# Queries and keys of two pairs in one set of three-term float32r products, in an audio transformer block

**Profile.** How to read it: one execution, slowest core, us unless ns; L and a number is a source line. 1 busy time by engine, 2 the same in 40 slices (tenths; PEclk the granted TensorE clock), 3 DMA queues, 4 the chain that set the end, 5 groups by cost and what they waited for, 6 DMA issues and landing times.

```text
span 364.6 us, 9388 instructions
## 1 busy us (share of the span) xinstructions
PE 316.6 (87%) x3086; PEld 255.6 (70%) x3086; DVE 270.8 (74%) x882; ACT 190.4 (52%) x578; POOL 150.8 (41%) x302
## 2 busy tenths in 40 slices
PE   4337799999999999999999999999999999998752
PEld 1326578777777777888777777777788877776541
DVE  2322577888888888888888888888888888887754
ACT  1004555555556556666555555665666655555421
POOL 6033344444444444444444444444444444432121
PEclk9999999999999999999999999999999999999975
DMA  6930111122111111121112222111211111222100
GB/s 131 219 119 10 27 22 24 35 38 37 36 23 33 32 35 33 36 36 35 35 33 38 38 36 36 19 33 34 36 35 35 35 36 34 37 36 37 24 14 30
DMA packets 61616, 15.06 MB, mean 41 GB/s; under 512 B 55552, under 2 KB 61184, under 8 KB 61440
## 3 DMA queue, kind: packets, MB, share of 16 engines
q1 hardware_dynamic: 61568, 14.46, 20.7%
HBM read 4.28 MB, written 4.19 MB: 23 GB/s over the span
## 4 chain that ended last, share of the span: by engine, by line
PE 37%; DVE 31%; POOL 13%; issue 9%; DMA 5%; SPq 3%; ACT 1%; DVEq 0%; POOLq 0%
PE ps_qk L768 15%; PE ps_p L736 13%; POOL rstd L348 9%; DVE xn L642 6%; DMA qkvb<-in_L_attn_b_qkv 4%; DVE stat L565 4%; DVE h L563 4%; PE ps_t L760 4%; POOL veps L346 3%; DVE stat L637 3%; DVE h L633 3%; DVE mv L557 3%; PE ps_s L782 2%; PE ps_o L811 2%; DVE ghit L624 2%
## 5 line engine op out<-in xcount | busy, mean ns | idle before, releaser
L346 POOL TENSOR_TENSOR veps<-mv,eps 128x1 f32<-128x1 f32 x64 | 13.2, 206 | 140.1 <-DVE mv L557 140.1
L768 PE MATMUL ps_qk<-xnT,wqkv 128*128 128x128 f32 x512 | 64.4, 280 | 1.7 <-ACT xnT L475 1.7
L768 PEld LDWEIGHTS ps_qk<-xnT,wqkv 128*128 128x128 f32 x512 | 61.5, 196 | 2.4 <-ACT xnT L475 2.2
L475 ACT COPY xnT<-ps_t 128x256 f32<-128x256 f32 x32 | 11.9, 373 | 92.7 <-PE ps_t L760 92.7
L782 PE MATMUL ps_s<-kdiag,qk 128*64 128x472 f32 x256 | 57.7, 572 | 2.3 <-DMA kdiag<-qk 2.3
L419 ACT ACTIVATE prob<-shifted 128x472 f32<-128x472 f32 x64 | 35.2, 597 | 38.3 <-DVE shifted L609 38.3
L442 ACT ACTIVATE qk<-ps_qk,qkvb 128x128 f32<-128x128 f32 x128 | 39.9, 368 | 6.4 <-PE ps_qk L768 6.4
L383 POOL TENSOR_TENSOR y<-y_raw,expb 128x256 f32<-128x256 f32 x32 | 23.3, 728 | 41.4 <-ACT y_raw L457 41.4
L760 PEld LDWEIGHTS ps_t<-ident,xn 128*128 128x128 f32 x64 | 6.8, 145 | 46.7 <-DVE xn L642 36.8
L609 DVE TENSOR_TENSOR shifted<-ps_s,top 128x472 f32<-128x472 f32 x64 | 38.3, 640 | 0.0
L348 POOL TENSOR_TENSOR rstd<-veps,half_exp 128x1 f32<-128x1 f32 x64 | 36.2, 566 | 5.0
(11 more groups left out here) (93 smaller groups left out, 691.6 us busy)
## 6 DMA issues: line engine op xcount, KB each, us to landing
kdiag<-qk SPq DMA_DIRECT2D x256, 14.8 KB, 1.9
out<-res SPq DMA_DIRECT2D x32, 128.0 KB, 2.0
vdiag<-v SPq DMA_DIRECT2D x64, 32.0 KB, 2.2
xT<-in_x SPq DMA_DIRECT2D x2, 960.0 KB, 12.2
wqkv<-in_L_attn_W_qkv SPq DMA_DIRECT2D x1, 768.0 KB, 13.9
wtok<-in_L_tok_W SPq DMA_DIRECT2D x1, 256.0 KB, 2.9
wout<-in_L_attn_W_out SPq DMA_DIRECT2D x1, 256.0 KB, 12.9
wffn<-in_L_ffn_w_expert SPq DMA_DIRECT2D x1, 256.0 KB, 12.5
```

Of the source, the lines that this page charges most:

```text
L768: last = nc.tensor.matmul(ps_qk[:, m, :], wqkv[:, c, P * m:P * m + P], xnT[u.par][:, c, :], start=(c == 0), stop=(c == KC - 1))
```

**Starting point.**

| what | before |
|---|---|
| median of 3 runs | 365.88 us (364.72 to 367.21) |
| profiled execution, its time | 366.34 us |
| its span in the profile | 364.6 us |
| TensorE matmul busy | 316.6 us (87%) |
| VectorE busy | 270.8 us (74%) |
| ScalarE busy | 190.4 us (52%) |
| GpSimd busy | 150.8 us (41%) |
| TensorE busy from 200 to 250 us | 47.64 us |
| VectorE busy from 200 to 250 us | 41.38 us |
| VectorE waits for the second norm's deviation, 100 to 300 us | 18.7 us, 20 times |
| TensorE waits for the normalized tokens, 100 to 300 us | 9.3 us, 20 times |

**Task.**

```python
h = frames(x) * window @ W_tok + b_tok
n = layernorm(h)
q, k, v = split(n @ W_qkv + b_qkv)           # 16 heads of 16
p = softmax(q @ k.T)                          # in each signal and head
h = h + (p / sqrt(256)) @ v @ W_out + b_out
n = layernorm(h)
expert = argmax(n @ w_gate)                   # 8 experts, 100 places each
h = h + gate * (kept in a place) * (n @ w_expert + b_expert)
```

**Patch.** The queries and keys of pairs u and u+1 (u even) are computed together, with the 256 token columns of both as the moving operand: the keys in the even step, the queries in the odd one. Each output chunk of 128 features is six float32r matmuls. The weights for it are split into a high and a low part once, at the start, by VectorE. The high and low parts of the normalized tokens hold two pairs, so normalization, transpose and tokens run one step further ahead, and there is one step more in all. The tiles of queries and keys and of the block-diagonal keys hold two pairs; the eight spreading DMAs run once for two pairs.

```diff
-FIRST_STEP, LAST_STEP = -4, PAIRS + 2
+FIRST_STEP, LAST_STEP = -5, PAIRS + 2
...
+        wqk_high, wqk_low = [sb(f"wqk_{part}", [P, KC, 2 * HID], F32R) for part in ("high", "low")]
...
-        qk = [sb(f"qk{j}", [P, 2 * KC, P]) for j in range(2)]
-        kdiag = [sb(f"kdiag{j}", [P, KC * 2, HG, TOK]) for j in range(2)]
+        qk = [sb(f"qk{j}", [P, 2 * KC, 2, P]) for j in range(2)]
+        kdiag = [sb(f"kdiag{j}", [P, KC * 4, HG, TOK]) for j in range(2)]
...
             def evacuate_qk(u, chunks, ready):
                 for m in chunks:
-                    nc.scalar.activation(qk[u.par][:, m, :], ps_qk[:, m, :], ACT.Identity, bias=qkb[:, m:m + 1]).then_inc(ready, 1)
+                    nc.scalar.activation(qk[u.quad][:, m, :, :].rearrange("f u q -> f (u q)"), ps_qk[:, m % KC, :], ACT.Identity,
+                                         bias=qkb[:, m:m + 1]).then_inc(ready, 1)
...
             def transposed_xn(u):
                 after(act, xnT_done, u)
-                after(act, qk_done, u - 2)
+                after(act, v_done, u - 3 - u.par)
+                nc.scalar.copy(xnT_high[u.quad][:, :, u.par, :], ps_t[:, 0:HID].rearrange("f (c q) -> f c q", c=KC)).then_inc(xnT_high_ready, 1)
                 after(act, xnT_low_ready, u - 2)
                 nc.scalar.copy(xnT[u.par][:], ps_t[:, 0:HID]).then_inc(xnT_ready, 1)
-                after(act, v_done, u - 2)
-                nc.scalar.copy(xnT_high[u.par][:], ps_t[:, 0:HID]).then_inc(xnT_high_ready, 1)
...
-                if t.n == -3:
+                if t.n == -4:
+                    split(s_w_qkv, 2 * 16, wqkv[:, :, 0:2 * HID], wqk_high, wqk_low, s_wqk_split)
                     value_bias()
...
-            def queries_keys(u):
-                after(pe, xnT_ready, u)
-                after_latest(pe, (carry_ready, u - 5, 1), (q_ready, u - 1, KC))
-                for m in range(2 * KC):
-                    for c in range(KC):
-                        last = nc.tensor.matmul(ps_qk[:, m, :], wqkv[:, c, P * m:P * m + P], xnT[u.par][:, c, :], start=(c == 0), stop=(c == KC - 1))
-                last.then_inc(qk_done, 1)
+            def project_quad(u, first, done):
+                terms = [(xnT_high, wqk_high), (xnT_high, wqk_low), (xnT_low, wqk_high)]
+                for m in range(KC):
+                    for k, (a, w) in enumerate(terms):
+                        if m == 0 and u.n == 0:
+                            pe.wait_ge(s_wqk_split, 1 + k % 2)
+                        if m == 0 and k == 2:
+                            after(pe, xnT_low_ready, u + 1)
+                        for c in range(KC):
+                            last = nc.tensor.matmul(ps_qk[:, m, :], w[:, c, P * (first + m):P * (first + m + 1)],
+                                                    a[u.quad][:, c, :, :].rearrange("f u q -> f (u q)"),
+                                                    start=(k == 0 and c == 0), stop=(k == 2 and c == KC - 1))
+                last.then_inc(done, 1)
+
+            def keys(u):
+                after(pe, xnT_high_ready, u + 1)
+                after(pe, carry_ready, u - 5)
+                after_quad(pe, q_ready, u - 2, KC)
+                project_quad(u, KC, k_done)
+
+            def queries(u):
+                after(pe, carry_ready, u - 4)
+                after_quad(pe, k_ready, u, KC)
+                project_quad(u, 0, q_done)
...
-                if (t + 2).exists():
-                    transpose_xn(t + 2)
+                if (t + 3).exists():
+                    transpose_xn(t + 3)
...
-                if (t + 2).exists():
-                    queries_keys(t + 2)
+                if (t + 2).exists() and t.par == 0:
+                    keys(t + 2)
+                if (t + 1).exists() and t.par == 1:
+                    queries(t + 1)
...
-                if (t + 3).exists() and not (t.n == -2):
-                    tokens(t + 3)
+                if (t + 4).exists() and not (t.n == -3):
+                    tokens(t + 4)
```

More of the change, by code:

```diff
@@ L37, in __init__ @@
         self.half = n // 2
+        self.quad = n // 2 % 2
     def exists(self):
@@ L70, in after_latest, with after_quad, after_pair_dma, after_quad_dma @@
             return
-def after_dma(eng, sems, pair, count):
+def after_quad(eng, sem, pair, each):
+    if pair.exists():
+        eng.wait_ge(sem, (pair.half + 1) * each)
+def after_pair_dma(eng, sems, pair, count):
     if pair.exists():
         eng.wait_ge(sems[pair.par], (pair.half + 1) * 16 * count)
+def after_quad_dma(eng, sems, pair, count):
+    if pair.exists():
+        eng.wait_ge(sems[pair.quad], (pair.half // 2 + 1) * 16 * count)
 def audio_tower(nc, x, tok_w, tok_b, w_qkv, b_qkv, w_out, b_out, w_gate, w_expert, b_expert,
@@ L122, in audio_tower @@
         xnT = [sb(f"xnT{j}", [P, KC, P]) for j in range(2)]
-        xnT_high = [sb(f"xnT_high{j}", [P, KC, P], F32R) for j in range(2)]
-        xnT_low = [sb(f"xnT_low{j}", [P, KC, P], F32R) for j in range(2)]
+        xnT_high = [sb(f"xnT_high{j}", [P, KC, 2, P], F32R) for j in range(2)]
+        xnT_low = [sb(f"xnT_low{j}", [P, KC, 2, P], F32R) for j in range(2)]
         v = [sb(f"v{j}", [P, HP, 2, HD]) for j in range(2)]
-        qk = [sb(f"qk{j}", [P, 2 * KC, P]) for j in range(2)]
-        kdiag = [sb(f"kdiag{j}", [P, KC * 2, HG, TOK]) for j in range(2)]
+        qk = [sb(f"qk{j}", [P, 2 * KC, 2, P]) for j in range(2)]
+        kdiag = [sb(f"kdiag{j}", [P, KC * 4, HG, TOK]) for j in range(2)]
         vdiag = [sb(f"vdiag{j}", [P, 2, HP, VW]) for j in range(2)]
@@ L167, in audio_tower @@
         ps_pT = ps("ps_pT", [P, HP, P])
-        ps_qk = ps("ps_qk", [P, 2 * KC, P])
+        ps_qk = ps("ps_qk", [P, KC, 2 * P])
         ps_t = ps("ps_t", [P, 512])
@@ L189, in audio_tower @@
         s_wv_split = sem("s_wv_split")
+        s_wqk_split = sem("s_wqk_split")
         s_wout_split = sem("s_wout_split")
@@ L200, in audio_tower @@
         xnT_done = sem("xnT_done")
-        qk_done = sem("qk_done")
+        k_done = sem("k_done")
+        q_done = sem("q_done")
         v_done = sem("v_done")
@@ L287, in spread_k @@
             def spread_k(u):
-                after(sp, k_ready, u, KC)
+                after_quad(sp, k_ready, u, KC)
                 for hh in range(HG):
                     rows = slice(HD * hh, HD * hh + HD)
-                    src = qk[u.par][rows, KC:2 * KC, :].rearrange("p c (b n) -> p (c b) n", b=2)[:, :, 0:TOK]
-                    sp.dma_start(kdiag[u.par][rows, :, hh, :], src).then_inc(s_kdiag[u.par], 16)
+                    src = qk[u.quad][rows, KC:2 * KC, :, :].rearrange("p c u (b n) -> p (c u b) n", b=2)[:, :, 0:TOK]
+                    sp.dma_start(kdiag[u.quad][rows, :, hh, :], src).then_inc(s_kdiag[u.quad], 16)
             def spread_v(u):
@@ L357, in split_xn @@
             def split_xn(u):
-                after(pool, xnT_high_ready, u)
-                after(pool, v_done, u - 2)
-                nc.gpsimd.tensor_tensor(xnT_low[u.par][:], xnT[u.par][:], xnT_high[u.par][:].bitcast(F32), ALU.subtract).then_inc(xnT_low_ready, 1)
+                after(pool, xnT_ready, u)
+                after(pool, v_done, u - 3 - u.par)
+                nc.gpsimd.tensor_tensor(xnT_low[u.quad][:, :, u.par, :], xnT[u.par][:], xnT_high[u.quad][:, :, u.par, :].bitcast(F32),
+                                        ALU.subtract).then_inc(xnT_low_ready, 1)
             def split_value_weights():
@@ L387, in step @@
                     expert_bias(t - 2)
-                if (t + 2).exists():
-                    split_xn(t + 2)
+                if (t + 3).exists():
+                    split_xn(t + 3)
                 if (t - 1).exists():
                     inverse_deviation(1, t - 1)
+                if (t + 4).exists():
+                    inverse_deviation(0, t + 4)
                 if (t + 3).exists():
[L393 to L398, removed]
+                    attention_residual(t + 3)
+                if (t + 5).exists() and not (t.n == -4):
                     split_samples(t + 5)
+                if t.n == -5:
+                    split_samples(t + 6)
                     split_value_weights()
@@ L423, in values @@
                 after(act, v_ready, u - 2, 2)
-                after_dma(act, s_vdiag, u - 2, 2)
+                after_pair_dma(act, s_vdiag, u - 2, 2)
                 nc.scalar.copy(v[u.par][:].rearrange("k p r d -> k (p r d)"), ps_t[:, 0:HID]).then_inc(v_copied, 1)
@@ L441, in evacuate_qk @@
                 for m in chunks:
-                    nc.scalar.activation(qk[u.par][:, m, :], ps_qk[:, m, :], ACT.Identity, bias=qkb[:, m:m + 1]).then_inc(ready, 1)
+                    nc.scalar.activation(qk[u.quad][:, m, :, :].rearrange("f u q -> f (u q)"), ps_qk[:, m % KC, :], ACT.Identity,
+                                         bias=qkb[:, m:m + 1]).then_inc(ready, 1)
             def keys(u):
-                after(act, qk_done, u)
-                after_dma(act, s_kdiag, u - 2, HG)
```

(74 more changed lines are left out.)

**After the run.** The kernel now needs 6.2% more time.

The kernel became slower: 387.8 us median of 4 runs (386.2 to 388.08) against 365.3 us for the kernel before (4 runs), a ratio of 1.062 with a 95% interval of 1.0589 to 1.0651. Neither the forecast of 362 us nor its range of 356 to 368 us held.

The account below looks back on a forecast made before the run. The prediction took the steady step as bound by TensorE and VectorE handing it back and forth, VectorE with hardly any slack. It summed 365.9 - 6 (steps) + 3 (filling) - 1 (end) = 362 us, range 356 to 368 us.

Parts of the forecast that it names:

- Twelve products of 256 columns take 1.46 us a step, 0.33 us less than before: TensorE, steady step: 12 float32r products replace eight float32 ones; about 1.46 us, as six took 0.73 us; 0.33 us less.
- VectorE can follow by 0.1 to 0.2 us a step, so 6 us in all: VectorE's residual, steady step: 0.1 us earlier if its small operation must end first, 0.2 us if overlapping; 6 us over some 30 steps.
- the step further ahead: Token work one step earlier: no shorter wait for normalized tokens, since tokens, statistics and transpose move together; no gain counted.
- The filling costs 3 us, and 1 us comes back at the end: Filling: first keys need pair 1, weights are split, 3 us later; end: one more step without VectorE token work, about 1 us back.
- Slower, at 370 us, would come from VectorE's queue and the longer filling: Strongest way to slower: VectorE's queue sets the step, no gain there, filling costs 4 us; chance 0.14 of slower by over 1%.

**Why the prediction was wrong.**

The main cause of the slowdown: the keys of two pairs need the low part of the newer pair in the very step in which that pair is transposed, and GpSimd made that part only behind its expert bias. TensorE stood still for 1.25 us in 14 of the 16 steps with keys and for 0.36 us in one more at the start (17.9 us in all), with the projection and VectorE's residual behind it. With the keys' low part left out of the products, and nothing else changed, the kernel took 366.2 us instead of 387.8 us; with all the work done but GpSimd's split placed ahead of its bias it took 372.4 us.

- **Twelve products of 256 columns take 1.46 us a step, 0.33 us less than before.** Right where they run unbroken: the groups of two start 0.24 us apart, which is 1.44 us for six groups.
- **VectorE can follow by 0.1 to 0.2 us a step, so 6 us in all.** The size was right once the wait was out of the way: with the keys' low part left out, steady steps took 9.6 to 9.7 us from scores to scores, against 9.84 to 9.90 us before, which is some 0.2 us a step. With all the work done and the split ahead of the bias, about half of it was there (19.5 against 19.7 us for a pair of steps). In the kernel as changed only the steps with queries had it, at about 9.5 us, and the steps with keys took about 11.2 us.
- **The step that failed: the sum counted what the products cost and not when their operands come.** The prediction took the row of products as free to start, and said of the step further ahead only that it would not shorten the wait for the normalized tokens. But the diff has a wait in it, for the low part of pair u+1, and that part is made in the same step. In the kernel before, the low part was made at the same late place, behind the same bias, and was first read a step later by the values; the trace lists nobody that waited for it. The change gave an operation that had been off the path a reader in the same step. GpSimd's timeline of the kernel before had the price:

```profile
206.78 0.73 POOL L383 TENSOR_TENSOR y<-y_raw,expb 128x256 f32<-128x256 f32 x1 [0.92 <-ACT y_raw L457]
207.47 0.72 POOL L360 TENSOR_TENSOR xnT_low<-xnT,xnT_high 128x256 fp32r<-128x256 f32 x1
```

The bias waited 0.92 us and ran 0.73 us, and the split of 0.72 us behind it ended at 208.19 us, while the products of that step ran from 206.34 us on.

- **The filling costs 3 us, and 1 us comes back at the end.** The end gave back 0.8 us. The filling was mis-sized: the first scores came 5.7 us later. The loads had even landed earlier in that execution (the chain's wait for them ended at 19.95 instead of 21.15 us), so that from there on the way to the first scores took 23.5 us instead of 16.5 us, 7 us more. The first keys had to wait for pair 1 (4.2 us of the later start). The first queries read pairs 0 and 1 alone, but in TensorE's order they stand behind the transpose of pair 2, which waited 2.93 us for its normalized tokens. With the split ahead of the bias and the token products moved early in the filling (371.5 against 372.4 us without that move), that second wait was gone, but the keys started later and the spreading DMAs of the keys ended the wait in its place. Queries ahead of that transpose were not tried.
- **Slower, at 370 us, would come from VectorE's queue and the longer filling.** This was the wrong road to slower: VectorE's queue did yield 0.2 us a step once the wait was gone, and the loss came through GpSimd, an engine that was busy 41% of the time and stood in no term of the sum.

With the wait taken away by leaving out the keys' low part, what is left adds up: the filling was 6.9 us longer than before (first scores at 44.62 us), and from the first to the last scores the kernel took 297.3 us instead of 302.3 us. The two nearly cancel: that kernel was 0.3% slower than the one before. With all the work done and the split ahead of the bias, the first scores came 7.5 us later than before, and from the first to the last scores it took 301.2 us: that kernel, at 372.4 us, is slower because of its filling. Which part of the filling could be won back with all work done stays open; only one other place for the tokens was tried.

**What to carry to other kernels.**

For each new reader of a buffer, find in the timeline when its last operand is written in the same step, on the engine's own queue, and not only how long the reader takes; an operation that nobody waited for may be late without anyone seeing it. A queue runs in its order, so an operation with ready inputs still stands behind a neighbour that waits: here the swap of two lines on an engine that was 40% busy was worth 15 us. The Trainium skill, "Perfetto Trace Analysis", Optimization Strategy, says to look for the gaps on the engine and for the instruction that ends them; here the gap of 1.25 us and its releaser named GpSimd's split at once.

**What the runs showed of the hardware.**

In the profiled execution of the kernel with the split ahead of the bias and the tokens early, TensorE's granted clock was low through much of the filling. The busy times and the granted clock of two stretches (us, busy us of each engine with instructions, PEclk, DMA share, GB/s):

```profile
30.00:40.00 10.00, 8.29 (x36) 7.71 (x37) 4.26 (x10) 2.14 (x6) 4.99 (x11) 0.50 0.02 3
40.00:50.00 10.00, 6.30 (x25) 3.12 (x25) 3.40 (x5) 2.23 (x7) 3.34 (x7) 0.67 0.24 29
```

0.50 is the lower of the two levels, 1.2 GHz; TensorE had been idle 10.5 and 3.1 us shortly before. The last groups of two products ahead of the first scores took 0.40 us each; then TensorE stood idle for 3.23 us, and the first scores took 3.42 us at a granted clock of 0.50 (44.7 to 48.2 us), against 1.80 us for the first scores in the kernel before. So this wait was paid for twice, as idle time and then in slower products, 1.6 us here. The Trainium skill, "TensorE: Matmul & The Clock Gate", What's actually happening, says that an idle TensorE falls to 1.2 GHz; these rows agree. The reading of the clock does not show every slow stretch: in the kernel with the split ahead of the bias and the tokens in their old place it is 1.00 from 30 to 40 us, where groups of two products took 0.63 us as they did here.
